# Rotation tables split over GpSimd, ScalarE and TensorE, and the whole turns of the far phases subtracted on TensorE

## The chip, the cores and the metric

The kernel runs on the 8 cores of one Trainium2 chip. Each core takes 4 of the 32 sequences and nothing is exchanged between cores. The metric is the device time of the slowest core in microseconds (us). Engines are named as the profile names them: PE is TensorE (PEld its weight loads), DVE is VectorE, ACT is ScalarE, POOL is GpSimd, and SP issues the DMAs.

## What is computed

```python
def token(log_dt, C, B, inv_A_real, A_imag):            # C is the input x, [..., 2]
    dt  = exp(log_dt)                                   # [128]
    A   = -exp(inv_A_real) + 1j * A_imag                # 64 states x 128 heads
    Cc  = B * C * (exp(A * dt) - 1.0) / A
    V   = exp(A * dt * arange(1024))                    # 1024 positions
    return 2.0 * einsum('chn,hnl->chl', Cc, V).real     # [32, 128, 1024]

def sconv(x, phazor, last):                             # inside 4 tower layers of width 128
    p = tanh(|phazor|) * exp(1j * angle(phazor))
    prog = p ** arange(L)
    return (causal convolution of x with prog + last * prog * p).real

h = token(...)
h = h + tower(layernorm(h))     # Win, 4 x (layernorm, silu, sconv, layernorm, MLP), Wout
h = h + ffn(layernorm(h))       # base matrix plus the top 2 of 8 rank-16 experts
```

## The kernel before

All engines run programs written out by hand, each in its own order; semaphores alone tie them together. On each engine the instructions run strictly in the order in which they are written, so a wait holds back everything behind it.

**Tables for the token part.** A position is split as l = 64 a + 8 b + c, so exp(A dt l) is a product of three small tables: two near ones (steps 1 and 8, eight entries each, `tab_d`) and a far one (step 64, sixteen entries, `far_d`). DVE computes dt and the pole's real part with a hand-written exponential series (lines 677 to 692), and from these `lam` (decay) and `turns` (phase per step, in whole turns). ACT then multiplies out: the magnitudes of the far table (L509), the phases `turn_n` (near, L514 and L521) and `turn_f` (far, 15 multiples, L518), the near magnitudes (L525). DVE takes the whole turns off each group of phases in two instructions, a rounding (L695) and a subtraction (L748); then ACT makes cosines and sines of it (`trigonometry`, L534 to L537, groups 0, 1, 2, where group 1 is the far table). DVE meanwhile works out the weights `w_re`, `w_im` of the input (L751 to L773), multiplies the tables by their magnitudes (`seeded`, L778) and the inputs by the weights (L786 to L792).

**Batches.** 16 batches of 8 heads follow. For each, DVE makes the operands (`sides`, L298 and L301, two instructions each, and a sum, L808), PE multiplies them (L1145, L1146), ACT moves the result out of PSUM (`evicted`, L574) and copies and squares it for the statistics (L566, L568). Three operand buffers exist: DVE's batch i waits for PE's batch i-3 (`s_kp`).

**Other work in the same time.** PE forms the column mean of the input weights (`wmean`, L1103) and the means of the wide weight matrix as its four pieces land (`column_means`, L1109), then subtracts the negated mean from the weights by adding it in PSUM (L1126, L1127). ACT negates the mean (L545), moves the column means out (L549, L550) and the centred weights (L553). POOL works out numerator and squared modulus of B/A (`nu_re`, `nu_im`, `mod`, L415 to L423) and builds the tower's rotation tables `cos_t` and `sin_t` (powers 0 to 127 of a unit phasor, 4 layers) by seven doublings (`rotation`, L407 to L410), which it then scales (`cos_s`, `sin_s`, L427, L428). The tables are first read in the tower.

After the batches come the statistics of the token part, the tower (software pipelined over 16 layer-sequence pairs), and the last part with the wide matrices.

Of the kernel before, what the change touches and what calls it, by code (L numbers as in the profile page):

```python
# [12 lines left out]
ALU = mybir.AluOpType  # L13
# [44 lines left out]
ROTATED = (0, 1, 6, 7)  # L58
PROJECTED = (4, 5, 3, 7)
# [19 lines left out]
NPOW = 7  # L79
# [52 lines left out]
def build_program(nc, x1, x2, params, vecs_in, bin_in, win_t, w1_t, w2_t, b2_in, wout_t, wcat_t, bbase_in,  # L132
                  lora_b, out):
    with ExitStack() as ctx:
        def sem(name):
            return ctx.enter_context(nc.semaphore(name))

        def held(stack, name, shape, dt=F32):
            return stack.enter_context(nc.sbuf_tensor(name, shape, dt))
# [44 lines left out]
        tmp_s = held(front, "tmp_s", [P, 4, NL, H // 2])  # L184

# [75 lines left out]
        s_tab, s_tanh = sem("t_tab"), sem("t_tanh")  # L261

# [25 lines left out]
        def vec(i):  # L288
            return vecs[:, i:i + 1]
# [52 lines left out]
        def _(pool):  # L342
# [30 lines left out]
            (r2, zero, rad, inv, cr, ci, mag, c1, c2, c3, _, _, ire, iim) = (cols[:, i] for i in range(14))  # L373
            pool.wait_ge(s_vecs, 16)
# [25 lines left out]
            def rotation(n):  # L400

                m = min(n, H - 1 - n)

                def by(part):
                    return part[:, :, n:n + 1].unsqueeze(1).broadcast_to([P, 2, NL, m])
                first = turn_t[:, :, :, 1:1 + m]
                tt(tmp_s[:, 0:2, :, 0:m], first, by(cos_t), ALU.mult)  # L407
                step(tt(tmp_s[:, 2:4, :, 0:m], first, by(sin_t), ALU.mult))
                tt(cos_t[:, :, n + 1:n + 1 + m], tmp_s[:, 0, :, 0:m], tmp_s[:, 3, :, 0:m], ALU.subtract)
                step(tt(sin_t[:, :, n + 1:n + 1 + m], tmp_s[:, 1, :, 0:m], tmp_s[:, 2, :, 0:m], ALU.add))  # L410

            b_ = par[:, A_IM]
            pool.wait_ge(s_poles, 1)
            pool.wait_ge(s_par[1], 16)
            tt(mod, a_, a_, ALU.mult)  # L415
            step(tt(na, b_, b_, ALU.mult))
            tt(mod, mod, na, ALU.add)
            tt(nu_re, par[:, B_IM], b_, ALU.mult)
            tt(nb, par[:, B_RE], a_, ALU.mult)
            tt(nu_im, par[:, B_RE], b_, ALU.mult)  # L420
            step(tt(nc_, par[:, B_IM], a_, ALU.mult))
            tt(nu_re, nu_re, nb, ALU.subtract)
            tt(nu_im, nu_im, nc_, ALU.add).then_inc(s_numer, 1)  # L423
# [75 lines left out]
        def _(act):  # L499
            a = nc.scalar.activation  # L500

            act.wait_ge(s_tab, 1)
            a(cols[:, 6], cols[:, 2], ACT.Tanh).then_inc(s_tanh, 1)
# [18 lines left out]
            ins.then_inc(s_mult, 1)  # L522
            for half in range(2):
# [6 lines left out]

            def trigonometry(group, turn, cosines, sines, sign):

                act.wait_ge(s_frac, group + 1)
# [6 lines left out]
            trigonometry(1, turn_f[:], far_d[:, 0, 1:COARSE], far_d[:, 1, 1:COARSE], SIG)  # L540
            trigonometry(2, turn_n[:, 1], tab_d[:, 0, 1], tab_d[:, 1, 1], SIG)


            act.wait_ge(s_wmean, 1)
            a(wmean[:], psum[:, 6, 0:D], ACT.Copy, scale=-1.0).then_inc(s_wneg, 1)  # L545
# [5 lines left out]

            act.wait_ge(s_wcen, 1)
            a(winm[:, :, 0:D], psum[:, 2:4, :].rearrange("p b (k d) -> p (b k) d", d=D), ACT.Copy).then_inc(s_winc, 1)  # L553
# [110 lines left out]
        def _(dve):  # L664
# [34 lines left out]
            step(ts(ex, par[:, INV_A:INV_A + 2], -87.0, 88.0, ALU.max, ALU.min))  # L699
            step(exp_whole(ex, 2))  # L700
            step(exp_whole_back(2))
            step(exp_rest(ex, 2))
            step(exp_rest_low(2))
            for i in range(len(EXP_TERMS)):
                step(exp_series(i, 2))
            step(stt(ex, eq, 1.0, es, ALU.add, ALU.mult))
            dve.wait_ge(s_par[1], 16)
            tt(psi, par[:, A_IM], dt_, ALU.mult).then_inc(s_poles, 1)
# [389 lines left out]
        def _(pe):  # L1098
# [3 lines left out]
            for k in range(A):  # L1102
                ins = mm(psum[:, 6, 0:D], over_l[:], winm[:, k, 0:D], start=(k == 0), stop=(k == A - 1))  # L1103
# [20 lines left out]
            for k in range(A):  # L1124
                o = psum[:, 2 + k // 4, k % 4 * D:(k % 4 + 1) * D]
                mm(o, ident[:], winm[:, k, 0:D], start=True, stop=False)  # L1126
                ins = mm(o, ident[:], wmean[:], start=False, stop=True)  # L1127
            ins.then_inc(s_wcen, 1)

            def batch(s):  # L1130

                pe.wait_ge(s_dvm, s + 1)
                if s == 0:

                    pe.wait_ge(w_sums, 1)
                wait(pe, s_ev, s - 3)
# [272 lines left out]
```

## Time and profile before

| What | Value |
|---|---|
| median of 3 runs | 250.42 us (250.42 to 250.52) |
| profiled execution, its own time | 250.47 us |
| its span, first to last instruction of the slowest core | 248.7 us |
| spans of the 8 cores | 247.6 to 248.7 us |
| busy: PE, DVE, ACT, POOL | 198.9, 210.6, 118.7, 102.3 us |

The profiled execution's own time is 1.77 us longer than its span; that is what lies around the instructions. Busy time of an engine is an average over stages with different limits, so each stage has to be looked at by itself.

### The profile page before, as it was taken

How to read it: one execution, taken by the hardware profiler on the slowest of the kernel's cores; microseconds unless marked ns; L12 is line 12 of the kernel's file. 1: busy time of each engine (PE TensorE's matmuls, PEld its weight loads, DVE VectorE, ACT ScalarE, POOL GpSimd, SP SyncE). 2: the span in 40 equal slices, each digit the busy share in tenths (PEclk: the TensorE clock that was granted, in tenths of full speed). 3: DMA queues.
4: the chain of work that ended last, by engine and by line, in shares of the span. 5: the costliest groups of instructions: out<-in, count | busy, mean ns of one | idle time of the engine just before them, and what ended most of it. 6: DMA issues, size and time to landing. Idle time of an engine off the chain costs nothing.

```text
span 248.7 us, 4331 instructions; the slowest of 8 cores (247.6 to 248.7 us)
## 1 busy us (share of the span) xinstructions
PE 198.9 (80%) x1526; PEld 172.3 (69%) x1526; DVE 210.6 (85%) x525; ACT 118.7 (48%) x282; POOL 102.3 (41%) x147
## 2 busy tenths in 40 slices
PE   0568307088698989966899999997999999999992
PEld 0524107088698989723678787876889989999891
DVE  4999999999999997789999889986597976695762
ACT  2499991016666565633667667774325120300100
POOL 6899993000000000145888788887314040050400
PEclk9979967759999999999999999999999999999999
DMA  5999960000000000000000000000000030201102
GB/s 103 298 331 302 342 220 0 0 3 0 3 3 0 3 0 3 1 0 3 0 1 3 1 0 3 0 1 0 4 0 3 0 84 3 86 0 53 34 0 84
DMA packets 5719, 12.27 MB, mean 49 GB/s; under 512 B 577, under 2 KB 3521, under 8 KB 5186
## 3 DMA queue, kind: packets, MB, share of 16 engines
q1 hardware_dynamic: 5698, 12.00, 15.6%
q8 instruction: 12, 0.20, 0.3%
q14 instruction: 9, 0.07, 0.1%
HBM read 9.90 MB, written 2.10 MB: 48 GB/s over the span
## 4 chain that ended last, share of the span: by engine, by line
PE 50%; DVE 39%; issue 5%; ACT 4%; DMA 1%; DVEq 0%
PE psum L1279 6%; PE psum L1281 6%; PE psum L1280 6%; PE psum L1214 6%; PE psum L1206 6%; DVE much_d L298 5%; DVE fine_d L301 5%; PE psum L1145 3%; PE psum L1146 3%; ACT zb L618 2%; PE psum L1161 2%; PE psum L1211 2%; DVE ex L692 2%; DVE res L829 2%; DVE tab_d L778 2%
## 5 line engine op out<-in xcount | busy, mean ns | idle before, releaser
L1145 PE MATMUL psum<-much_d,fine_d 128*64 128x64 f32 x256 | 33.6, 234 | 13.3 <-DVE much_d L808 13.3
L1145 PEld LDWEIGHTS psum<-much_d,fine_d 128*64 128x64 f32 x256 | 27.0, 147 | 14.5 <-DVE much_d L808 14.1
L1279 PE MATMUL psum<-wbh,xh 128*128 128x324 f32 (+1 forms) x96 | 33.4, 348 | 0.0
L1146 PE MATMUL psum<-much_d,fine_d 128*64 128x64 f32 x256 | 32.9, 232 | 0.0
L574 ACT ACTIVATE kt<-psum 64x256 f32<-64x256 f32 (+1 forms) x32 | 19.0, 594 | 29.2 <-PE psum L1146 29.0
L1281 PE MATMUL psum<-wbh,xl 128*128 128x324 f32 (+1 forms) x96 | 32.5, 338 | 0.0
L1280 PE MATMUL psum<-wbl,xh 128*128 128x324 f32 (+1 forms) x96 | 32.5, 338 | 0.0
L433 POOL TENSOR_TENSOR rsk<-rsk,powers 128x3 f32<-128x3 f32 (+1 forms) x2 | 1.4, 716 | 65.8 <-DVE rsk L822 65.8
L1146 PEld LDWEIGHTS psum<-much_d,fine_d 128*64 128x64 f32 x256 | 27.0, 148 | 0.0
L459 POOL TENSOR_TENSOR wbl<-wraw,wbh 128x580 fp32r<-128x580 f32 x16 | 24.8, 1550 | 0.0
L1109 PE MATMUL psum<-wraw,over_l 128*128 128x512 f32 (+1 forms) x48 | 19.0, 537 | 4.2 <-DMA wraw<-wcat_t 4.2
L606 ACT ACTIVATE hid<-psum,vecs 128x128 f32<-128x128 f32 x64 | 18.2, 367 | 7.5 <-PE psum L1206 7.5
L1206 PE MATMUL psum<-zb,w 128*128 128x128 f32 x128 | 18.4, 287 | 3.4 <-ACT zb L618 3.4
L298 DVE TENSOR_TENSOR much_d<-xw,far_d 128x512 f32<-128x512 f32 x32 | 20.6, 684 | 0.1
L301 DVE TENSOR_TENSOR fine_d<-tab_d 128x512 f32<-128x512 f32 x32 | 20.6, 685 | 0.0
L1206 PEld LDWEIGHTS psum<-zb,w 128*128 128x128 f32 x128 | 15.5, 191 | 6.9 <-ACT zb L618 6.9
L1281 PEld LDWEIGHTS psum<-wbh,xl 128*128 128x128 f32 x96 | 18.0, 188 | 1.4
L1279 PEld LDWEIGHTS psum<-wbh,xh 128*128 128x128 f32 x96 | 18.1, 189 | 1.3
L1280 PEld LDWEIGHTS psum<-wbl,xh 128*128 128x128 f32 x96 | 18.1, 188 | 1.3
L494 POOL TENSOR_TENSOR rso<-rso,powers 128x1 f32<-128x1 f32 x4 | 2.6, 646 | 39.5 <-DVE rso L1034 39.5
L1214 PE MATMUL psum<-w,hid 128*128 128x128 f32 x128 | 18.5, 288 | 0.0
L1214 PEld LDWEIGHTS psum<-w,hid 128*128 128x128 f32 x128 | 15.5, 191 | 1.9
(235 smaller groups left out, 512.9 us busy)
## 6 DMA issues: line engine op xcount, KB each, us to landing
wraw<-wcat_t SPq DMA_DIRECT2D x4, 1160.0 KB, 14.9
w<-w_t SPq DMA_DIRECT2D x2, 1024.0 KB
out<-h SPq DMA_DIRECT2D x8, 162.0 KB, 4.0
out<-h SPq DMA_DIRECT2D x4, 188.0 KB, 2.4
winm<-win_t SPq DMA_DIRECT2D x1, 512.0 KB, 6.7
woraw<-wout_t SPq DMA_DIRECT2D x1, 512.0 KB, 13.8
lbraw<-lora_b SPq DMA_DIRECT2D x1, 512.0 KB, 13.7
bbase<-bbase_in SPq DMA_DIRECT2D x1, 512.0 KB, 14.5
```

Source lines behind the costliest of these rows:

```text
L298: yield tt(dst.rearrange("p h (a c) -> p h a c", c=C), xw[:, part, t, :].unsqueeze(2).broadcast_to(wide_x), far[:, part, :, t].rearrange(" ...
L301: yield tt(dst.rearrange("p h (b a) -> p h b a", a=8), near[:, part, 0, t].unsqueeze(2).broadcast_to(wide_p), near[:, 1 - part, 1, t].unsq ...
L459: tt(wbl[:, k, n], wraw[:, k, n], wbh[:, k, n].bitcast(F32), ALU.subtract).then_inc(w_lo, 1)
L574: ins = a(dst, src, ACT.Copy)
L1109: ins = mm(psum[:, bank, 0:cols_.stop - cols_.start], over_l[:], wraw[:, k, cols_], start=(k == 0), stop=(k == A - 1))
L1145: mm(o, fine_d[:, s % DB, 0, h], much, start=True, stop=False)
L1146: ins = mm(o, fine_d[:, s % DB, 1, h], much, start=False, stop=True)
L1206: mm(psum[:, bank, at:at + H], w1[:, lay, f * P:(f + 1) * P], zb[:, u], start=True, stop=True).then_inc(t_w1, 1)
L1214: ins = mm(psum[:, STREAM[c], 0:D], hid[:, u, f], w2[:, lay, f], start=False, stop=(f == FC - 1), skip_group_check=True)
L1279: mm(dst, xh[:, u, k, :], wbh[:, k, o:o + n], start=(k == 0), stop=False)
L1280: mm(dst, xh[:, u, k, :], wbl[:, k, o:o + n], start=False, stop=False)
L1281: return mm(dst, xl[:, u, k, :], wbh[:, k, o:o + n], start=False, stop=(bank == 4 and k == A - 1))
```

## The change

Four edits come together.

1. DVE's series computes the exponential of log_dt alone (128 columns in place of 256); ACT takes the exponential of the pole's real part and the two squares of the modulus. POOL does the rest of the numerator first of all, ahead of its small column work.
2. Of the seven doublings POOL keeps those for 1, 2, 4 and 8. For 16, 32 and 64 ACT multiplies (`parts`), PE adds and subtracts with an identity and a negated identity (`joined`), and ACT copies the result back (`joined_out`). ACT also does the scaling. These stand between the first batches on PE and ACT.
3. DVE no longer subtracts the whole turns of the far phases. PE does it (`remainders`) by 4 matmuls with the identity and 4 with the negated identity into 4 PSUM banks, behind the second of eight column means; ACT reads the phases from PSUM.
4. ACT negates the weights' mean ahead of the near magnitudes and the sines. The `Tanh` of the phasor's radius, which ACT did first of all, moves to the place behind it.

```diff
 ROTATED = (0, 1, 6, 7)
+JOINED = 4
+WMEAN, WCEN, FRAC = 1, 1, 3
-NPOW = 7
+ON_POOL = (1, 2, 4, 8)
+ON_TENSOR = (16, 32, 64)
...
-            for k in range(NPOW):
-                rotation(1 << k)
-            scale = vecs[:, SCL:SCL + NL].unsqueeze(2).broadcast_to([P, NL, H])
-            tt(cos_s[:], cos_t, scale, ALU.mult).then_inc(s_tab, 1)
-            tt(sin_s[:], sin_t, scale, ALU.mult).then_inc(s_tab, 1)
+            for n in ON_POOL:
+                last = rotation(n)
+            last.then_inc(s_low, 1)
...
+            def parts(i):
+                n = ON_TENSOR[i]
+                m = min(n, H - 1 - n)
+                for l in range(NL):
+                    for at, part in ((0, cos_t), (2, sin_t)):
+                        ins = a(tmp_s[:, at:at + 2, l, 0:m], turn_t[:, :, l, 1:1 + m], ACT.Copy,
+                                scale=part[:, l, n:n + 1])
+                ins.then_inc(s_parts, 1)
...
+            act.wait_ge(s_low, 1)
+            parts(0)
             act.wait_ge(s_wcen, 1)
...
+            joined_out(0)
+            parts(1)
...
+                if s == 0:
+                    joined_out(1)
+                    parts(2)
+                if s == 1:
+                    joined_out(2)
+                    for tab, scaled in ((cos_t, cos_s), (sin_t, sin_s)):
+                        for l in range(NL):
+                            ins = a(scaled[:, l], tab[:, l], ACT.Copy, scale=vec(SCL + l))
+                        ins.then_inc(s_tab, 1)
...
-            step(ts(ex, par[:, INV_A:INV_A + 2], -87.0, 88.0, ALU.max, ALU.min))
-            step(exp_whole(ex, 2))
+            ts(ex, par[:, INV_A:INV_A + 2], -87.0, 88.0, ALU.max, ALU.min).then_inc(s_clamp, 1)
+            dve.wait_ge(s_clamp, 1)
+            log_dt = ex[:, 1:2]
+            step(exp_whole(log_dt, 1))
...
-                step(whole_turns(whole, turn))
-                tt(turn, turn, whole, ALU.subtract).then_inc(s_frac, 1)
+                ins = whole_turns(whole, turn)
+                if group == 1:
+                    ins.then_inc(s_whole, 1)
+                else:
+                    step(ins)
+                    tt(turn, turn, whole, ALU.subtract).then_inc(s_frac, 1)
...
+            def remainders():
+                pe.wait_ge(s_mult, 2)
+                pe.wait_ge(s_whole, 1)
+                pe.wait_ge(s_nident, 1)
+                for j in range(0, COARSE - 1, 4):
+                    n = min(4, COARSE - 1 - j)
+                    o = psum[:, FRAC + j // 4, 0:n * H]
+                    mm(o, ident[:], turn_f[:, j:j + n], start=True, stop=False)
+                    ins = mm(o, nident[:], far_d[:, 0, 1 + j:1 + j + n], start=False, stop=True)
+                ins.then_inc(s_rem, 1)
...
+                if k == 1:
+                    remainders()
             ins.then_inc(w_sum, 1)
...
+            pe.wait_ge(s_trig, 2)
+            joined(0)
...
             for s in range(BATCHES):
                 batch(s)
+                if s < 2:
+                    joined(s + 1)
```

How the instructions stand on three engines, before and now. The brackets name the semaphores that an instruction waits for.

DVE where the whole turns come off the three groups of phases (`turn_n` steps 1, `turn_f`, `turn_n` steps 8), before:

```order
L695 TENSOR_SCALAR tab_d<-turn_n 128x1024 [waits k_mult,s_const,s_dve]
L748 TENSOR_TENSOR turn_n<-turn_n,tab_d 128x1024 [waits s_dve]
L695 TENSOR_SCALAR far_d<-turn_f 128x1920 [waits k_mult]
L748 TENSOR_TENSOR turn_f<-turn_f,far_d 128x1920 [waits s_dve]
L695 TENSOR_SCALAR tab_d<-turn_n 128x1024 [waits k_mult]
L748 TENSOR_TENSOR turn_n<-turn_n,tab_d 128x1024 [waits s_dve]
```

The same place now:

```order
L745 TENSOR_SCALAR tab_d<-turn_n 128x1024 [waits k_mult,s_const,s_dve]
L805 TENSOR_TENSOR turn_n<-turn_n,tab_d 128x1024 [waits s_dve]
L745 TENSOR_SCALAR far_d<-turn_f 128x1920 [waits k_mult]
L745 TENSOR_SCALAR tab_d<-turn_n 128x1024 [waits k_mult]
L805 TENSOR_TENSOR turn_n<-turn_n,tab_d 128x1024 [waits s_dve]
```

The subtraction of the 1920 far phases is gone from DVE; its rounding stays.

ACT from the near phases to the first sines, before:

```order
L521 ACTIVATE turn_n<-base_t 128x128 x7
L525 ACTIVATE mag_n<-col 128x128 x14
L528 ACT_TABLE_LOAD
L528 ACTIVATE col<-col 128x128
L529 ACTIVATE col<-col,vecs 128x128
L534 ACTIVATE tab_d<-turn_n 128x1024 [waits k_frac]
```

And now, up to the far table's first instruction:

```order
L535 ACTIVATE turn_n<-base_t 128x128 x7
L538 ACTIVATE wmean<-psum 128x128 [waits p_wmean]
L540 ACTIVATE cols<-cols 128x4 [waits t_tab]
L543 ACTIVATE mag_n<-col 128x128 x14
L546 ACT_TABLE_LOAD
L546 ACTIVATE col<-col 128x128
L547 ACTIVATE col<-col,vecs 128x128
L555 ACTIVATE tab_d<-turn_n 128x1024 [waits k_frac]
L556 ACTIVATE tab_d<-turn_n,vecs 128x1024
L558 ACTIVATE tab_d<-tab_d,vecs 128x1024 [waits k_abs]
L555 ACTIVATE far_d<-psum 128x1920 [waits k_rem]
```

Two small instructions came in ahead of `mag_n`, and the far sines now wait for PE's remainders (`k_rem`).

PE from the second column mean on, now (before, the L1109 rows of the third column mean followed at once, and the centring, L1126, followed the eighth):

```order
L1166 MATMUL psum<-wraw,over_l 128x512
L1179 MATMUL psum<-turn_f,ident 128x512 [waits k_nident,k_whole,k_mult]
L1180 MATMUL psum<-far_d,nident 128x512
L1179 MATMUL psum<-turn_f,ident 128x512
L1180 MATMUL psum<-far_d,nident 128x512
L1179 MATMUL psum<-turn_f,ident 128x512
L1180 MATMUL psum<-far_d,nident 128x512
L1179 MATMUL psum<-turn_f,ident 128x384
L1180 MATMUL psum<-far_d,nident 128x384
L1166 MATMUL psum<-wraw,over_l 128x136 [waits s_wcat1]
```

Eight matmuls stand between the second and the third column mean; each is carried out in two passes, as every float32 matmul in this profile.

## Rows read from the trace of the kernel before

**Rows 1.** The profile page: span, DVE's busy time, and the chain that ended last by engine.

```profile
span 248.7 us, 4331 instructions; the slowest of 8 cores (247.6 to 248.7 us)
...
PE 198.9 (80%) x1526; PEld 172.3 (69%) x1526; DVE 210.6 (85%) x525; ACT 118.7 (48%) x282; POOL 102.3 (41%) x147
...
PE 50%; DVE 39%; issue 5%; ACT 4%; DMA 1%; DVEq 0%
```

**Rows 2.** Timeline of DVE, first and last group of 16 batches: start, us, engine, line.

```profile
47.66 1.29 DVE L298 TENSOR_TENSOR much_d<-xw,far_d 128x512 f32<-128x512 f32 x2
...
97.19 0.69 DVE L808 TENSOR_TENSOR much_d<-much_d 128x512 f32<-128x512 f32 x1
```

**Rows 3.** Timeline of DVE, the exponential series and what follows it.

```profile
5.41 2.72 DVE L692 SCALAR_TENSOR_TENSOR ex<-ex 128x256 f32<-128x256 f32 x6
...
8.83 0.28 DVE L709 SCALAR_TENSOR_TENSOR col<-ex 128x128 f32<-128x128 f32 x1
9.15 0.23 DVE L712 TENSOR_SCALAR col<-col 128x128 f32<-128x128 f32 x1
```

**Rows 4.** Timeline of all engines: the parameters' second DMA, a numerator instruction, and DVE beside it.

```profile
1.65 0.42 SPq L321 DMA_DIRECT2D par<-params  x1
...
14.84 0.63 POOL L421 TENSOR_TENSOR wcol<-par,ex 128x128 f32<-128x128 f32 x1
...
15.08 1.54 DVE L692 SCALAR_TENSOR_TENSOR ex<-ex 128x128 f32<-128x128 f32 x3
```

**Rows 5.** DMA issues by line: KB each, median us from issue to landing.

```profile
par<-params SPq DMA_DIRECT2D x1, 192.0 KB, 4.6
```

**Rows 6.** Timeline of ACT from the far magnitudes to the negated mean.

```profile
9.55 3.10 ACT L509 ACTIVATE mag_f<-col 128x128 f32<-128x128 f32 x15 [2.11 <-DVE col L713]
12.55 2.56 ACT L514 ACTIVATE turn_n<-col,vecs 128x128 f32<-128x128 f32 x8
...
23.38 1.28 ACT L528 ACT_TABLE_LOAD   x1
...
28.21 1.79 ACT L534 ACTIVATE far_d<-turn_f 128x1920 f32<-128x1920 f32 x1
...
33.47 1.04 ACT L534 ACTIVATE tab_d<-turn_n 128x1024 f32<-128x1024 f32 x1
...
36.49 0.25 ACT L545 ACTIVATE wmean<-psum 128x128 f32<-128x128 f32 x1
```

**Rows 7.** Timeline of all engines: DVE from the far subtraction to the batches, POOL beside it.

```profile
20.61 2.16 DVE L748 TENSOR_TENSOR turn_f<-turn_f,far_d 128x1920 f32<-128x1920 f32 x1
...
31.36 1.09 POOL L408 TENSOR_TENSOR tmp_s<-turn_t 128x504 f32<-128x504 f32 x1
31.48 1.13 DVE L773 TENSOR_TENSOR wcol<-wcol 128x128 f32<-128x128 f32 x1
...
32.53 2.28 DVE L778 TENSOR_TENSOR tab_d<-tab_d,mag_n 128x2048 f32<-128x2048 f32 x1
...
34.73 1.20 DVE L786 TENSOR_TENSOR xw<-x1s,wcol 128x512 f32<-128x512 f32 x1
...
39.99 0.69 DVE L791 TENSOR_TENSOR xw<-xw,xt 128x512 f32<-128x512 f32 x1
...
41.20 4.15 DVE L778 TENSOR_TENSOR far_d<-far_d,mag_f 128x3840 f32<-128x3840 f32 x1
45.27 2.29 DVE L778 TENSOR_TENSOR tab_d<-tab_d,mag_n 128x2048 f32<-128x2048 f32 x1
```

**Rows 8.** Timeline of PE: column means, four matmuls in eight passes.

```profile
22.08 2.45 PE L1109 MATMUL psum<-wraw,over_l 128*128 128x136 f32 x8 [0.70 <-DMA wraw<-wcat_t]
```

**Rows 9.** Stretches: PE busy (passes), granted clock (1.00 is 2.4 GHz), DMA share, GB/s.

```profile
20.00:29.00 9.00, 6.27 (x21) 1.00 0.98 312
50.90:56.80 5.90, 5.86 (x55) 0.50 0.01 3
60.30:62.50 2.20, 2.08 (x32) 1.00 0.00 0
```

More of the change, by code:

```diff
@@ L249, in build_program @@
         s_const, s_ident, s_dve, s_pool = (sem("s_" + n) for n in ("const", "ident", "dve", "pool"))
-        (s_lam, s_turns, s_base, s_mult, s_mag, s_half, s_frac, s_abs, s_trig, s_seed, s_poles, s_numer, s_quot,
+        (s_lam, s_turns, s_base, s_mult, s_mag, s_half, s_frac, s_abs, s_trig, s_seed, s_numer, s_quot,
          s_one, s_weight, s_xt, s_xw) = (
             sem("k_" + n) for n in ("lam", "turns", "base", "mult", "mag", "half", "frac", "abs", "trig", "seed",
-                                    "poles", "numer", "quot", "one", "weight", "xt", "xw"))
+                                    "numer", "quot", "one", "weight", "xt", "xw"))
         s_dq, s_dvm, s_kp, s_ev, s_evd = (sem("g_" + n) for n in ("dq", "dvm", "kp", "ev", "evd"))
@@ L261, in build_program @@
         s_tab, s_tanh = sem("t_tab"), sem("t_tanh")
+        s_clamp, s_ea, s_low, s_nident, s_parts, s_joined, s_turned, s_whole, s_rem = (
+            sem("k_" + n) for n in ("clamp", "ea", "low", "nident", "parts", "joined", "turned", "whole", "rem"))
         (t_bn, t_mv, t_xn, t_tp, t_s) = ([sem(f"t_{n}{w}") for w in "12"] for n in ("bn", "mv", "xn", "tp", "s"))
@@ L373, in _ @@
             (r2, zero, rad, inv, cr, ci, mag, c1, c2, c3, _, _, ire, iim) = (cols[:, i] for i in range(14))
+            b_ = par[:, A_IM]
+            pool.wait_ge(s_par[1], 16)
+            tt(nu_re, par[:, B_IM], b_, ALU.mult)
+            tt(nu_im, par[:, B_RE], b_, ALU.mult)
+            pool.wait_ge(s_ea, 1)
+            tt(nb, par[:, B_RE], a_, ALU.mult)
+            step(tt(nc_, par[:, B_IM], a_, ALU.mult))
+            tt(nu_re, nu_re, nb, ALU.subtract)
+            tt(nu_im, nu_im, nc_, ALU.add)
+            pool.wait_ge(s_ea, 3)
+            tt(mod, mod, na, ALU.add).then_inc(s_numer, 1)
             pool.wait_ge(s_vecs, 16)
@@ L500, in _ @@
             a = nc.scalar.activation
-            act.wait_ge(s_tab, 1)
-            a(cols[:, 6], cols[:, 2], ACT.Tanh).then_inc(s_tanh, 1)
+            act.wait_ge(s_ident, 1)
+            a(nident[:], ident[:], ACT.Copy, scale=-1.0).then_inc(s_nident, 1)
+            act.wait_ge(s_clamp, 1)
+            a(a_, a_, ACT.Exp).then_inc(s_ea, 1)
+            act.wait_ge(s_par[1], 16)
+            a(na, par[:, A_IM], ACT.Square).then_inc(s_ea, 1)
+            act.wait_ge(s_ea, 2)
+            a(mod, a_, ACT.Square).then_inc(s_ea, 1)
             act.wait_ge(s_lam, 1)
@@ L522, in _ @@
             ins.then_inc(s_mult, 1)
+            act.wait_ge(s_wmean, 1)
+            a(wmean[:], psum[:, WMEAN, 0:D], ACT.Copy, scale=-1.0).then_inc(s_wneg, 1)
+            act.wait_ge(s_tab, 1)
+            a(cols[:, 6], cols[:, 2], ACT.Tanh).then_inc(s_tanh, 1)
             for half in range(2):
@@ L529, in _ @@
             a(sn, turns, ACT.Sin, scale=vec(SIG)).then_inc(s_half, 1)
+            rest_f = psum[:, FRAC:FRAC + 4, :].rearrange("p b n -> p (b n)")[:, 0:(COARSE - 1) * H].rearrange(
+                "p (j h) -> p j h", j=COARSE - 1)
             def trigonometry(group, turn, cosines, sines, sign):
-                act.wait_ge(s_frac, group + 1)
+                act.wait_ge(*((s_rem, 1) if group == 1 else (s_frac, group // 2 + 1)))
                 a(cosines, turn, ACT.Abs).then_inc(s_abs, 1)
@@ L539, in _ @@
             trigonometry(0, turn_n[:, 0], tab_d[:, 1, 0], tab_d[:, 0, 0], NSIG)
-            trigonometry(1, turn_f[:], far_d[:, 0, 1:COARSE], far_d[:, 1, 1:COARSE], SIG)
+            trigonometry(1, rest_f, far_d[:, 0, 1:COARSE], far_d[:, 1, 1:COARSE], SIG)
             trigonometry(2, turn_n[:, 1], tab_d[:, 0, 1], tab_d[:, 1, 1], SIG)
-            act.wait_ge(s_wmean, 1)
-            a(wmean[:], psum[:, 6, 0:D], ACT.Copy, scale=-1.0).then_inc(s_wneg, 1)
             act.wait_ge(w_sum, 1)
@@ L746, in _ @@
                 dve.wait_ge(s_mult, group + 1)
-                step(whole_turns(whole, turn))
-                tt(turn, turn, whole, ALU.subtract).then_inc(s_frac, 1)
+                ins = whole_turns(whole, turn)
+                if group == 1:
+                    ins.then_inc(s_whole, 1)
+                else:
+                    step(ins)
+                    tt(turn, turn, whole, ALU.subtract).then_inc(s_frac, 1)
             dve.wait_ge(s_numer, 1)
@@ L1102, in _ @@
             for k in range(A):
-                ins = mm(psum[:, 6, 0:D], over_l[:], winm[:, k, 0:D], start=(k == 0), stop=(k == A - 1))
+                ins = mm(psum[:, WMEAN, 0:D], over_l[:], winm[:, k, 0:D], start=(k == 0), stop=(k == A - 1))
             ins.then_inc(s_wmean, 1)
@@ L1128, in _, with joined @@
             ins.then_inc(s_wcen, 1)
+            def joined(i):
+                n = ON_TENSOR[i]
+                m = min(n, H - 1 - n)
+                pe.wait_ge(s_parts, i + 1)
+                for at, first, second, matrix in ((0, 0, 3, nident), (256, 1, 2, ident)):
+                    o = psum[:, JOINED, at:at + NL * m]
+                    mm(o, ident[:], tmp_s[:, first, :, 0:m], start=True, stop=False)
+                    ins = mm(o, matrix[:], tmp_s[:, second, :, 0:m], start=False, stop=True)
+                ins.then_inc(s_joined, 1)
+            pe.wait_ge(s_trig, 2)
+            joined(0)
             def batch(s):
```

44 lines of the change are left out of this document (23 added, 21 removed).

## Prediction

> **What bounds the kernel now.** The page comes first: DVE is busy 85% of a span of 248.7 us, and in the chain that ended last PE has 50% and DVE 39% [rows 1]. That share says nothing of the stage that the change touches, which is the first 48 us and the batches behind them. So the timeline of DVE is read next. Its 16 batches run from 47.66 to 97.8 us [rows 2], 3.13 us each, and the rows between show no idle time: PE and ACT wait for DVE there, not the reverse. When the first batch starts therefore sets when the last one ends, and what is left, 151 us of statistics, tower and last part, has nothing in it that is tied to a fixed time: the DMAs carry next to nothing after the batches begin [rows 9]. One microsecond off DVE's start at 47.66 is one microsecond off the kernel, as long as PE and ACT keep up.
>
> Ahead of the batches three engines are full at once. DVE has no long wait from the series on. ACT runs without a gap from the far magnitudes at 9.55, released by DVE's `lam`, to the negated mean at 36.49 [rows 6]. And POOL's work makes DVE's longer: the last weight instruction, 128 columns, takes 1.13 us beside a POOL instruction of 1.09 [rows 7], while an instruction of the same size beside smaller POOL work takes 0.28 [rows 3]. The four input products take from 34.73 to 39.99, 1.3 each, the two sums behind them, without POOL, 0.6 each [rows 7].
>
> **The series on DVE.** Nine three-operand instructions of 256 columns follow each other at 0.45 us (2.72 for 6); at 128 columns the step from one to the next dependent one is 0.32 (8.83 to 9.15) [rows 3]. That is 1.2 us, and about 0.3, an estimate by the same ratio, for the four smaller ones of the chain: 1.5 together. Against it stands POOL's numerator, which moves from 12 to 16 us to the moment when the second parameters land, 1.65 + 4.6 = 6.2 us [rows 4, 5], so beside the end of the series. Seven instructions are left of nine. Their price is read where they stood: three series instructions of 128 columns took 1.54 there, 0.51 each [rows 4], so 0.2 more than 0.32. Five or six such instructions of DVE lie in the new place before `lam`: 1.1 us. `lam` comes 0.4 us earlier. The bounds of the 1.1 are 0 (POOL's work falls between DVE's) and 7 x 0.45 = 3.2 (each POOL instruction holds DVE up for its whole length, 0.63 at most [rows 4], about 0.45 in the mean). I take 1.1, the row of the same instructions.
>
> The last weight row shows the full wait [rows 7]. The Trainium skill, "SBUF — State Buffer", section "SBUF: two separate sides", states this as a rule: DVE with two inputs from SBUF and POOL reading SBUF exclude each other for a whole instruction. By it the 3.2 could be due, by the row of the same instructions 1.1; that rule is a rival below.
>
> **ACT up to the first sines.** All of ACT's chain behind `lam` moves 0.4 earlier, and the negated mean and the `Tanh` now stand in it ahead of the near magnitudes: 0.25 for the mean [rows 6], about as much for the `Tanh` at the most, 0.4 together as they overlap a little. The gain is used up: the first group of sines still ends at 28.2, where the far group begins now [rows 6]. The exponential and the two squares lie ahead of `lam` in ACT's idle time (2.11 us idle there [rows 6]) and cost nothing; without that cover some 0.2 each.
>
> **DVE up to the tables.** Between 20.61 and 32.53 DVE has 11.9 us of work [rows 7]. It begins 1.5 earlier, loses the far subtraction of 2.16, and the POOL work beside the last weights is gone, 0.85 or so on each of the last two alone. DVE would be ready for the first table by 19.1 + 11.9 - 2.2 - 1.7 = 27.1 or earlier; ACT's cosines come at 28.2. So ACT becomes the bound here, and 32.53 - 28.2 = 4.3 us is the gain at the first table. The rest from rows: first table 2.2 (32.53 to 34.73), four products at 0.6 instead of 1.3 (2.4 instead of 5.26), two sums 1.2, far table 4.07, near table 2.39 up to 47.66 [rows 2, 7]. 28.2 + 2.2 + 2.4 + 1.2 + 4.07 + 2.39 = 40.5. The batches begin 7.1 us earlier: 4.3 at the first table, 2.85 in the products.
>
> **The remainders on PE.** Four matmuls of 2592 columns in all, counting both passes, took 2.45 at full clock [rows 8, 9]. The remainders are 1920 x 2 matmuls x 2 passes = 7680 columns: 7.3 us. They start when DVE's far rounding is done, which ends about 1.5 earlier than the 20.6 at which the subtraction began [rows 7], so at 19.1, and end at 26.4. ACT wants them at 28.2: hidden, with 1.8 to spare. DVE wants the far sines only at 28.2 + 2.2 + 3.6 = 34.0, and ACT has them at 28.2 + 5.26 = 33.5 (28.21 to 33.47 [rows 6]), so another 0.5. Three pairs of column means (2.45 each) and the centring (4096 columns, 3.9) follow without a gap, to 37.6. Before, PE waited at this place for the negated mean of 36.49 [rows 6]; now the mean is there long before.
>
> **The rotation tables.** POOL's three largest doublings and the scaling leave POOL; that is the relief used above. ACT gets 24 products with a scale per partition, which I price at the 0.32 of the row with a bias per partition (2.56 for 8 [rows 6]); below 0.2 or above 0.64 I see no reason. After ACT's last sines (36.5) and the column means (0.7) the first eight end at 39.9, the second at about 44. DVE's first operands come at 40.5 + 3.1 = 43.7, so PE's first batch waits for neither. From there PE at 0.50 of its clock, as it was in its first batches after a wait [rows 9], takes 3.4 for a batch (5.86 for 55 passes, 32 in a batch), and 1.9 for the second join (1024 columns): 49.0. The clock is back after 5.9 us of work [rows 9], at 49.6; the second batch ends at 51. ACT has moved batch 0 out by 48.3, the join by 49.5, the last eight products by 52.1. Third join 1.9 (2016 columns), third batch 2.1 [rows 9]: 56.1. DVE's sixth batch wants its buffer at 40.5 + 5 x 3.13 = 56.2. It fits by 0.1, so up to 0.5 may be lost here. ACT's eight scalings (2.6) fall behind that and are caught up at 1.1 spare per batch.
>
> **Sum.** The profiled execution's own time is 250.47, 0.05 above the median of its runs, and 1.77 more than its span. 250.47 - 7.1 = 243.4 us. A difference of 0.2%, 0.5 us, is about what a measurement of this kernel can tell from none.
>
> **Rivals.** Early `lam`: the moved numerator costs nothing. ACT and all behind it come 1.1 earlier, 242.3. For it: POOL and DVE may alternate; against it the 0.51 [rows 4].
>
> Numerator blocks: 3.2 instead of 1.1, `lam` late, 245.5. For it the 1.13 beside 1.09 [rows 7]; against it that in the old place DVE lost far less than POOL's sum.
>
> ACT's products at 0.64: the last eight end at 54.7, the third batch at 58.7, DVE waits 2.4: 245.8. For it: two-block outputs; against it 0.32 [rows 6].
>
> Products stay at 1.3: the input products are long for their broadcast operand and not for POOL: 246.2. Against it: the batches' products have one too and take 0.65 (1.29 for 2 [rows 2]).
>
> Remainders at half clock: twice 7.3, so until 33.6; far sines at 38.9 instead of 34.0, 248.3.
>
> Half clock from the remainders through the first batches, the rival on the other side: remainders 33.6, column means 48.3, centring 56, first join and batch 60.4, second 65.7, third 72.9. DVE's sixth batch began at 63.3 before; it would begin 9.6 later, 260. It decides once the third batch ends after 63.3, that is if about half of that work runs at half clock. For it: PE pauses before the remainders, and fell to 0.50 after a wait before [rows 9]. Against it: 20 to 29 us ran at 1.00 with PE busy 6.27 of 9 [rows 9], and now there is less pause.
>
> The Trainium skill, "TensorE: Matmul & The Clock Gate", section "Part 1: The HAM clock gate", has idleness as the state of half clock and activity as what lifts it; that is the rule by which this rival would come about, and the two rows agree with it.
>
> **Chances.** Forecast 0.57 (242.8 to 244.5), early `lam` 0.09, numerator blocks 0.08, ACT's products 0.08, products stay 0.05, remainders 0.05, half clock 0.08. The last, part of the way, can end within 0.2% (0.03) or above (0.05). The range 241.8 to 246.4 leaves out the last two, 0.13. Faster 0.92, same 0.03, slower 0.05.
>
> **What would show it.** `lam` (start of the far magnitudes on ACT) at 9.1 to 9.2; remainders from 19.1 to 26.4, clock 1.00 behind the start; ACT's far cosines at 28.2, not waiting for PE; first table on DVE at 28.2 behind a wait for ACT; four products at 0.6; first batch at 40.5 with 16 batches at 3.13. A wait of DVE inside the batches for PE, a far group on ACT later than 28.5, or `lam` after 9.6 would make it wrong.

## The result and the profile after

The changed kernel takes 243.53 us (median of 4 runs, 243.51 to 243.88) against 250.42 for the kernel before: a ratio of 0.9728, 95% interval 0.9711 to 0.9745. On another chip, later, the ratio was 0.9742 (0.9729 to 0.9756). The forecast was 243.4 us. Medians and ratios leave out three runs (271.79 us of the kernel before, 257.73 and 262.04 of two versions below) in which the cores of one die showed a lower granted clock and took longer.

The profile page (PE's busy time grew, POOL's shrank; answers to [rows 1]):

```profile
span 241.7 us, 4435 instructions; the slowest of 8 cores (240.5 to 241.7 us)
...
PE 207.4 (86%) x1566; PEld 177.1 (73%) x1566; DVE 200.7 (83%) x524; ACT 128.9 (53%) x321; POOL 86.2 (36%) x131
...
PE 56%; DVE 21%; ACT 16%; issue 4%; DMA 1%; DVEq 0%
```

DVE's share of the last chain fell from 39% to 21% and ACT's rose from 4% to 16%. The timeline of DVE on core 1, the slowest, shows where (start, us, engine, line; in brackets the idle time before and what ended it):

```profile
3.39 0.29 DVE L749 TENSOR_SCALAR ex<-par 128x256 f32<-128x256 f32 x1 [3.39 <-DMA par<-params]
...
5.29 2.46 DVE L742 SCALAR_TENSOR_TENSOR ex<-ex 128x128 f32<-128x128 f32 x6
...
8.67 0.54 DVE L762 SCALAR_TENSOR_TENSOR col<-ex 128x128 f32<-128x128 f32 x1
...
18.13 1.16 DVE L745 TENSOR_SCALAR far_d<-turn_f 128x1920 f32<-128x1920 f32 x1 [0.30 <-ACT turn_f L532]
19.88 0.69 DVE L745 TENSOR_SCALAR tab_d<-turn_n 128x1024 f32<-128x1024 f32 x1 [0.59 <-ACT turn_n L535]
...
25.36 0.29 DVE L817 SCALAR_TENSOR_TENSOR wcol<-col 128x128 f32<-128x128 f32 x1 [1.43 <-ACT col L547]
...
27.81 0.28 DVE L830 TENSOR_TENSOR wcol<-wcol 128x128 f32<-128x128 f32 x1
28.45 2.29 DVE L835 TENSOR_TENSOR tab_d<-tab_d,mag_n 128x2048 f32<-128x2048 f32 x1 [0.37 <-ACT tab_d L558]
30.66 0.68 DVE L843 TENSOR_TENSOR xw<-x1s,wcol 128x512 f32<-128x512 f32 x1
...
40.85 1.29 DVE L305 TENSOR_TENSOR much_d<-xw,far_d 128x512 f32<-128x512 f32 x2
...
90.39 0.69 DVE L865 TENSOR_TENSOR much_d<-much_d 128x512 f32<-128x512 f32 x1
```

DVE now waits for ACT four times ahead of the first table (0.30, 0.59, 1.43, 0.37 us). The last weight instruction takes 0.28 where it took 1.13 [rows 7], the input products 0.6 from start to start where they took 1.3, and the first batch starts at 40.85 instead of 47.66 [rows 2]. The 16 batches keep their 3.13 us and DVE waits for nothing between them, so the 6.81 us gained at the first batch are nearly the whole gain: the span shrank by 7.0.

The timeline of ACT (answers to [rows 6]):

```profile
9.65 3.10 ACT L523 ACTIVATE mag_f<-col 128x128 f32<-128x128 f32 x15 [3.33 <-DVE col L766]
...
19.65 0.31 ACT L538 ACTIVATE wmean<-psum 128x128 f32<-128x128 f32 x1
19.86 0.18 ACT L540 ACTIVATE cols<-cols 128x4 f32<-128x4 f32 x1
19.94 3.48 ACT L543 ACTIVATE mag_n<-col 128x128 f32<-128x128 f32 x14
...
28.26 1.75 ACT L555 ACTIVATE far_d<-psum 128x1920 f32<-128x1920 f32 x1
...
37.10 1.81 ACT L575 ACTIVATE tmp_s<-turn_t 128x32 f32<-128x32 f32 x8
...
49.52 2.43 ACT L575 ACTIVATE tmp_s<-turn_t 128x126 f32<-128x126 f32 x8
```

The far group starts at 28.26, right behind the first sines, without a wait for PE. The timeline of PE shows why, and its stretches show the clock (columns as in [rows 9], with PEld, DVE, ACT and POOL busy between PE and the clock):

```profile
19.44 1.73 PE L1179 MATMUL psum<-turn_f,ident 128*128 128x512 f32 x2
...
25.95 0.81 PE L1180 MATMUL psum<-far_d,nident 128*128 128x384 f32 x2
26.60 6.70 PE L1166 MATMUL psum<-wraw,over_l 128*128 128x136 f32 x24
...
44.13 0.47 PE L1233 MATMUL psum<-much_d,fine_d 128*64 128x64 f32 x2 [4.00 <-DVE much_d L865]
```

```profile
14.00:26.60 12.60, 11.64 (x25) 5.58 (x26) 9.83 (x21) 12.57 (x48) 9.12 (x27) 1.00 0.96 314
...
44.00:48.00 4.00, 3.87 (x33) 3.75 (x34) 3.96 (x8) 0.15 (x1) 0.00 (x0) 0.50 0.00 0
48.00:50.00 2.00, 2.00 (x25) 1.88 (x26) 1.97 (x4) 1.92 (x5) 0.00 (x0) 0.98 0.00 0
```

On this core the remainders run from 19.44 to 26.6 at 2.4 GHz (1.00). After the pause of 4.00 us PE's first batch runs at 1.2 GHz (0.50), and the clock is back by 48 to 50. Other cores differ. On core 3 the remainders run at half clock for part of the time, as on core 0 (0.79):

```profile
19.44:26.60 7.16, 7.16 (x14) 3.05 (x14) 5.16 (x12) 7.13 (x23) 4.04 (x12) 0.76 0.96 309
```

They end at 27.35 on core 0 and at 27.63 on core 3. ACT begins the far group there at 27.82 and 28.10, still without a wait, but with 0.5 us to spare.

### The profile page after: what moved, and what is told of

Same layout as the page of the kernel before. It is cut to its first block, busy times and chain, and to the rows that moved or that the text cites. A ratio compares the mean times of both kernels' runs of the same rounds, so it can differ in the third digit from the quotient of the medians.

```text
span 241.7 us, 4435 instructions; the slowest of 8 cores (240.5 to 241.7 us)
## 1 busy us (share of the span) xinstructions
PE 207.4 (86%) x1566; PEld 177.1 (73%) x1566; DVE 200.7 (83%) x524; ACT 128.9 (53%) x321; POOL 86.2 (36%) x131
## 4 chain that ended last, share of the span: by engine, by line
PE 56%; DVE 21%; ACT 16%; issue 4%; DMA 1%; DVEq 0%
PE psum L1369 6%; PE psum L1371 6%; PE psum L1370 6%; PE psum L1304 6%; PE psum L1296 6%; PE psum L1233 4%; PE psum L1234 4%; ACT zb L668 3%; PE psum L1249 2%; PE psum L1301 2%; DVE res L886 2%; DVE far_d L835 2%; DVE much_d L305 2%; PE psum L1261 2%; DVE fine_d L308 2%
## 5 line engine op out<-in xcount | busy, mean ns | idle before, releaser
L1233 PE MATMUL psum<-much_d,fine_d 128*64 128x64 f32 x256 | 32.5, 230 | 4.8 <-DVE much_d L865 4.7
L1234 PE MATMUL psum<-much_d,fine_d 128*64 128x64 f32 x256 | 31.9, 228 | 0.0
L1233 PEld LDWEIGHTS psum<-much_d,fine_d 128*64 128x64 f32 x256 | 26.1, 143 | 6.2 <-DVE much_d L865 5.4
L1234 PEld LDWEIGHTS psum<-much_d,fine_d 128*64 128x64 f32 x256 | 26.2, 144 | 0.0
L1166 PE MATMUL psum<-wraw,over_l 128*128 128x512 f32 (+1 forms) x48 | 19.1, 547 | 2.5 <-DMA wraw<-wcat_t 2.5
```

Source lines behind the costliest of these rows:

```text
L1166: ins = mm(psum[:, bank, 0:cols_.stop - cols_.start], over_l[:], wraw[:, k, cols_], start=(k == 0), stop=(k == A - 1))
L1233: mm(o, fine_d[:, s % DB, 0, h], much, start=True, stop=False)
L1234: ins = mm(o, fine_d[:, s % DB, 1, h], much, start=False, stop=True)
```

## The experiments

The page shows one core. The start of DVE's first batch was therefore read on all eight cores of each kernel's profile, and the table gives its mean beside the time. Kernels are compared by their ratios to the kernel before, since that ran between 250.4 and 250.8 us on the chips used; the half-width of each interval is 0.0013 to 0.0026, that is 0.3 to 0.65 us.

| Kernel | ratio | us | first batch, mean of 8 cores |
|---|---|---|---|
| before | 1 | 250.42 | 47.54 |
| changed | 0.9728, 0.9742 | 243.53, 244.27 | 40.46, 40.54 |
| subtraction back on DVE | 0.9737 | 244.24 | 40.54 |
| series and numerator back | 0.9787 | 245.47 | 41.81 |
| mean negated late | 0.9717 | 243.75 | 40.36 |
| without the split | 0.9925 | 248.80 | 45.63 |
| split alone | 0.9765 | 244.72 | 41.93 |
| near turns on DVE | 0.9693, 0.9681 | 243.24, 242.72 | 39.28, 39.20 |
| near turns and subtraction on DVE | 0.9768 | 244.63 | 41.43 |
| near turns on DVE, chunks 1, 6, 7, 8 | 0.9727 | 243.90 | 39.13 |
| near turns on DVE, chunks 1, 5, 6, 8 | 0.9685 | 242.90 | 39.27 |

**The subtraction back on DVE** (edit 3 undone):

```diff
-                if group == 1:
-                    ins.then_inc(s_whole, 1)
-                else:
-                    step(ins)
-                    tt(turn, turn, whole, ALU.subtract).then_inc(s_frac, 1)
+                step(whole_turns(whole, turn))
+                tt(turn, turn, whole, ALU.subtract).then_inc(s_frac, 1)
...
-                if k == 1:
-                    remainders()
```

> The changed kernel with DVE subtracting the far phases' whole turns again; PE forms no remainders. Theory (ACT's chain of phases, magnitudes and sines sets when DVE's first table starts; DVE waits 0.3, 0.6, 1.4 and 0.4 us in the front): the 2.2 us go into these waits, first batch at most 0.2 later than the 40.85 of the changed kernel, 243.5 to 243.8 us. Rival (DVE's own work still sets the start): 2.2 us later, 245.7.

The first batch starts within 0.1 us of the changed kernel's and the ratios overlap. The theory held. DVE of core 1:

```profile
18.83 2.16 DVE L801 TENSOR_TENSOR turn_f<-turn_f,far_d 128x1920 f32<-128x1920 f32 x1
...
28.00 2.29 DVE L831 TENSOR_TENSOR tab_d<-tab_d,mag_n 128x2048 f32<-128x2048 f32 x1 [0.37 <-ACT tab_d L558]
```

The 2.16 us are back, the waits of 0.59 and 1.43 are gone, and the last wait for ACT is the same 0.37. TensorE's remainders save DVE time that it spends waiting.

**The series and the numerator back** (edit 1 undone):

```diff
-            step(exp_whole(log_dt, 1))
+            step(exp_whole(ex, 2))
...
-            a(a_, a_, ACT.Exp).then_inc(s_ea, 1)
...
-            pool.wait_ge(s_ea, 3)
-            tt(mod, mod, na, ALU.add).then_inc(s_numer, 1)
```

> The changed kernel with the exponential series on 256 columns again and the numerator on POOL behind its column work, no exponential or squares on ACT. Theory: what counts is when DVE releases ACT's far magnitudes, which comes 0.3 to 0.4 us later, and all of ACT's chain with it: 243.9. Rival (DVE's work sets the start): the whole 1.5 us of the longer series come back, 245.0.

The first batch came 1.3 us later and the time rose by about as much, three times what the theory gave. `lam` explains 0.4 of it: from DVE's first instruction to ACT's far magnitudes it took 6.64 us against 6.26 (means of eight cores). The rest lies behind: from the far magnitudes to the far phases (`turn_f`) ACT takes 6.19 to 6.43 us, and 5.36 on every core of the changed kernel. Two further releases by DVE lie there, of `turns` and of `base_t`, which the theory had left out. Timeline of all engines, core 0:

```profile
12.16 0.49 DVE L734 TENSOR_SCALAR ex<-ex 128x128 f32<-128x128 f32 x1
12.53 0.45 POOL L429 TENSOR_TENSOR wcol<-par,ex 128x128 f32<-128x128 f32 x1
12.68 0.44 DVE L769 TENSOR_TENSOR col<-col 128x128 f32<-128x128 f32 x1
...
13.16 2.57 ACT L521 ACTIVATE turn_n<-col,vecs 128x128 f32<-128x128 f32 x8 [0.50 <-DVE col L769]
```

With POOL's numerator beside it, DVE's work between `lam` and `turns` takes 0.44 to 0.49 an instruction, and ACT, done with the far magnitudes, waits 0.50 for `turns`. By these rows the two moves together gain 0.4 ahead of `lam` and about twice that behind it, where the numerator used to stand; no run took the series and the numerator apart.

**The mean negated late** (edit 4 undone in part; the `Tanh` stays where the change put it):

```diff
-            act.wait_ge(s_wmean, 1)
-            a(wmean[:], psum[:, WMEAN, 0:D], ACT.Copy, scale=-1.0).then_inc(s_wneg, 1)
             act.wait_ge(s_tab, 1)
...
             trigonometry(2, turn_n[:, 1], tab_d[:, 0, 1], tab_d[:, 1, 1], SIG)
+            act.wait_ge(s_wmean, 1)
+            a(wmean[:], psum[:, WMEAN, 0:D], ACT.Copy, scale=-1.0).then_inc(s_wneg, 1)
```

> The changed kernel with the weights' mean negated behind the sines, as before the change. Theory: ACT's chain to the first sines is 0.2 us shorter, so 243.3; the centring on PE moves from 33.1 to about 36.7 and still ends well ahead of the first batch. Rival (the early mean is what frees PE for the first join and batch): PE's first join comes 4 us later and the third batch is late for DVE's sixth, 244.5 or more.

The first batch starts 0.1 to 0.2 us earlier, as expected; the ratio is lower by 0.0011 to 0.0025, less than the two intervals together. PE centres the weights later here, so the pause ahead of its first batch is 0.98 us and not 4.00. The clock is at 0.50 during the centring (38 to 40), behind a wait of 3.82 us for the mean, and at 2.4 GHz in the first batches (stretches of core 1):

```profile
44.00:48.00 4.00, 4.00 (x59) 3.77 (x57) 3.96 (x8) 3.30 (x11) 0.00 (x0) 1.00 0.00 0
```

That the time hardly moves shows that half clock in the first batches of the changed kernel costs little: DVE waits for PE on no core here, and in the changed kernel's two profiles on one core, once, for 0.17 us.

**Without the split** (edit 2 undone, the rest kept):

```diff
-            for n in ON_POOL:
-                last = rotation(n)
-            last.then_inc(s_low, 1)
+            for n in ON_POOL + ON_TENSOR:
+                rotation(n)
...
+            tt(cos_s[:], cos_t, scale, ALU.mult).then_inc(s_tab, 1)
+            tt(sin_s[:], sin_t, scale, ALU.mult).then_inc(s_tab, 1)
```

> The changed kernel with the rotation tables built on POOL alone again, all seven doublings and the scaling, and no join on TensorE. Theory (POOL's large doublings lengthen DVE's weight instructions and the four input products, and the split takes that away): the weights take about 5 us instead of 2.7, the products about 1.2 each instead of 0.65, and the first batch starts near 45.3 instead of 40.8: about 247.9 us. Rival (POOL's work costs DVE nothing once ACT is the bound, and the products are long for their broadcast operand): the first batch stays at 40.8 and the time at 243.5 us.

The first batch comes 5.1 us later than in the changed kernel and the time rises by 4.6 to 4.9. The theory held, with 45.6 for the first batch where it had 45.3. Timeline of all engines, core 0:

```profile
28.95 1.09 POOL L427 TENSOR_TENSOR tmp_s<-turn_t 128x504 f32<-128x504 f32 x1
29.05 1.13 DVE L814 TENSOR_TENSOR wcol<-wcol 128x128 f32<-128x128 f32 x1
...
31.64 2.28 DVE L821 TENSOR_TENSOR tab_d<-tab_d,mag_n 128x2048 f32<-128x2048 f32 x1
31.64 3.17 POOL L434 TENSOR_TENSOR cos_s<-turn_t,vecs 128x512 f32<-128x512 f32 x1
33.84 1.52 DVE L829 TENSOR_TENSOR xw<-x1s,wcol 128x512 f32<-128x512 f32 x1
34.78 1.49 POOL L435 TENSOR_TENSOR sin_s<-turn_t,vecs 128x512 f32<-128x512 f32 x1
35.28 1.53 DVE L830 TENSOR_TENSOR xt<-x2s,wcol 128x512 f32<-128x512 f32 x1
36.73 0.68 DVE L831 TENSOR_TENSOR xw<-x2s,wcol 128x512 f32<-128x512 f32 x1
```

The two engines take turns by whole instructions. DVE's table takes its usual 2.28 and POOL's scaling 3.17, twice its twin's 1.49 that follows beside shorter DVE rows (1.09 beside still shorter ones in the kernel before, core 0 below); then DVE's products take 1.5 each until POOL is through at 36.27, and 0.68 from then on. The Trainium skill, "SBUF — State Buffer", section "SBUF: two separate sides", states this as an exclusive lock of the shared port pair for a whole instruction, and these rows agree with it. They also show how to read POOL's rows: their length holds POOL's own waits, so adding up POOL's durations overstates what DVE loses.

**The split alone** (the kernel before with edit 2 only):

```diff
-            for k in range(NPOW):
-                rotation(1 << k)
...
+            for n in ON_POOL:
+                last = rotation(n)
+            last.then_inc(s_low, 1)
...
```

> The kernel before with the split of the rotation tables alone: the series at its old width, POOL's numerator in its old place, the far subtraction on DVE and the negated mean behind the sines. Theory (POOL's doublings are the largest single cost and the other edits mostly uncover the same wait of DVE for ACT): first table near 29.5, first batch near 41.9, about 244.9 us, so 5.5 of the 7 us from this edit alone. Rival (the gains add up, and the split has only its share, the products): about 247.5 us.

Both numbers of the theory were met: first table at 29.7 on core 0, first batch at 41.93 in the mean, 244.72 us. This edit alone gives 5.6 of the 7.0 us at the first batch. The theory's reason was not met. DVE waits for ACT on no core ahead of the first table, which starts 0.45 to 1.08 us after ACT has gone on to the far group (0.2 in the changed kernel). With the split alone DVE's own work therefore still sets that start, and the other edits take work off DVE until ACT sets it. ACT's own chain is shorter in the changed kernel, too; its timeline on core 0 shows the delay that edit 1 takes away:

```profile
12.93 2.59 ACT L524 ACTIVATE turn_n<-col,vecs 128x128 f32<-128x128 f32 x8 [0.26 <-DVE col L770]
16.19 3.11 ACT L528 ACTIVATE turn_f<-base_t 128x128 f32<-128x128 f32 x15 [0.67 <-DVE base_t L780]
```

ACT waits 0.93 us for DVE's `turns` and `base_t` here, and on no core in the changed kernel.

**The near turns on DVE** (a further step: ACT no longer multiplies out the second near phases, DVE does it in one instruction):

```diff
-            for j in range(1, NEAR):
-                ins = a(turn_n[:, 1, :, j], base_t[:, 0], ACT.Copy, scale=float(j))
-            ins.then_inc(s_mult, 1)
...
+                    step(tt(turn_n[:, 1], base_t[:, 0].unsqueeze(2).broadcast_to([P, H, NEAR]),
+                            iota8[:].unsqueeze(1).broadcast_to([P, H, NEAR]), ALU.mult))
```

> The changed kernel with the second group of near phases (seven products on ACT, 1.64 us) made by one DVE instruction of 1024 columns against the iota, behind the far rounding. Theory (ACT bounds the front): ACT's sines come 1.6 us earlier, DVE's weights are ready 1.4 earlier, first batch at 39.4, 242.1. Rival (DVE bounds the front): the added 1.1 us on DVE make it 244.6.

The first batch moved by 1.2 us in the mean, where 1.4 were expected (39.4 against 40.85). The ratio, 0.9693, was 0.0035 below the first one of the changed kernel, 0.9 us, with the kernels on different chips. As that left open whether some of the gain had been lost later, both were run again on one chip:

> The changed kernel once more, on the same chip as the next two, so that they are compared directly: 243.5 us, ratio to the kernel before 0.9728.

> The version in which DVE multiplies out the second near turns, beside the changed kernel on the same chip. If its gain stands: 0.6 to 0.9 us under the changed kernel. If the earlier ratio was the chip's: within 0.2 us of it. Between 98 and 110 us some cores fall to half clock, others not.

There they stand 1.5 us apart by their ratios (244.27 and 242.72), more than the 0.6 to 0.9 expected. The gain stands, and no loss behind the first batch is shown: from the first batch to the end the mean over eight cores was 200.8 and 201.0 us in the changed kernel's two profiles and 201.5 and 200.8 in this version's two. DVE of core 6 in the second run:

```profile
18.84 1.23 DVE L801 TENSOR_TENSOR turn_n<-base_t,iota 128x1024 f32<-128x1024 f32 x1
...
26.77 2.28 DVE L835 TENSOR_TENSOR tab_d<-tab_d,mag_n 128x2048 f32<-128x2048 f32 x1
```

No wait for ACT is left ahead of the first table on this core, and on four others only one of 0.34 for `turn_f`: DVE is the bound again. No kernel of the study is faster.

The spare time of PE's remainders is used up here. In each of the two profiles ACT waits for them on three cores, for 0.17 to 1.41 us; ACT of core 6 in the first run:

```profile
27.76 1.77 ACT L551 ACTIVATE far_d<-psum 128x1920 f32<-128x1920 f32 x1 [1.41 <-PE psum L1180]
```

The granted clock was 0.50 there from 19 to 22 us, while the remainders ran. DVE then waited 0.23 us for the far sines; no other core of the sixteen shows such a wait.

**The same with the subtraction back on DVE**, the edit of the first experiment on top of this version:

> The version in which ACT no longer multiplies out the second near turns (DVE does it in one instruction), with the far subtraction back on DVE. Theory (in the changed kernel the subtraction on DVE is hidden because DVE waits for ACT; here DVE is the bound, so it costs its full length): first batch 2.1 later than in the version it is made from, about 245.3 us. Rival (still hidden, or TensorE's remainders give nothing in any version): about 243.2 us.

The first batch starts 2.2 us later than without it, and the ratio is 0.0075 to 0.0087 higher, 1.9 to 2.2 us. The theory held: the same 8 matmuls that are worth nothing in the changed kernel are worth the whole subtraction once ACT is faster (core 0, without a wait for ACT):

```profile
19.04 2.21 DVE L801 TENSOR_TENSOR turn_f<-turn_f,far_d 128x1920 f32<-128x1920 f32 x1
...
29.11 2.28 DVE L836 TENSOR_TENSOR tab_d<-tab_d,mag_n 128x2048 f32<-128x2048 f32 x1
```

**Column-mean chunks moved** (the near-turns version with another split of the late column means):

```diff
-LATE_CHUNKS = (1, 4, 6, A)
+LATE_CHUNKS = (1, 6, 7, A)
```

> The version in which ACT no longer multiplies out the second near turns, with two of the late column-mean chunks moved ahead of the first transposed block (chunk limits 1, 6, 7, 8 instead of 1, 4, 6, 8), where TensorE idled about 2 us on every core and then ran at a lower granted clock on some. Theory (that idle time is what cost this version part of its earlier start): the clock of 101 to 107 us stays at 1.00 on all cores, about 242.3 us against 243.2. Rival (the clock there is set by something else, or the moved chunks are late for the transposes): 243.2 us or above.

The theory fell: on seven of the eight cores the clock fell somewhere between 101 and 115 us. On core 6 it held until 107 us and then fell for longer. PE now pauses longer between the transposes, where the moved chunks used to be (1.23 and 1.50 us ahead of `scan_c`, against 0.37 and 0.64 without the move). That these pauses are the cause is argued and not shown, as core 4 has the same ones and stayed at 1.00. Stretches of core 6:

```profile
107.00:110.00 3.00, 1.50 (x7) 1.22 (x6) 2.93 (x10) 1.43 (x3) 1.99 (x4) 0.71 0.00 0
110.00:115.00 5.00, 5.00 (x22) 4.40 (x21) 4.29 (x13) 2.37 (x7) 4.31 (x5) 0.50 0.00 0
```

The first batch is unchanged and the ratio 0.0034 to 0.0046 higher, about 1 us; the first of these lies just inside the two intervals together, the second just outside. One chunk moved instead of two:

> The same version with one late column-mean chunk moved ahead of the first transposed block (limits 1, 5, 6, 8). Theory, formed after the two-chunk version fell (moved work only moves the pause of TensorE behind the transposes, where the lower clock costs more): between the two versions, 0.2 to 0.5 us above the one with limits 1, 4, 6, 8. Rival (a pause of about 1 us at either place keeps the clock at 1.00 on all cores): 0.3 to 0.6 us below it.

The ratio is the same as with no chunk moved (0.9685 against 0.9681). The rival fell, as four cores dropped to half clock for a time and nothing was gained; the theory's 0.2 us lies within the intervals and is not shown. Some cores fall to half clock between 101 and 115 us and others do not, in nearly every version, in the changed kernel too (cores 4 and 6). What such a short fall costs could not be separated from the scatter of 0.5 to 1 us between cores.

## Why the prediction was right, and where it missed

**What bounds the kernel.** Right. The span follows the first batch: 200.7 us from there to the end before (mean of eight cores), 200.8 and 201.0 after. The first batch moved by 7.0 to 7.1 in the mean over the cores, as predicted. In the profiled cores it was 6.81 (40.85 against 40.5): the first parameters landed at 3.39 there and at 2.96 in the core profiled before. That 0.43 has nothing to do with the change, as the mean over eight cores is 3.0 in both kernels.

**Series and numerator.** The sum up to `lam` was right: 6.26 us from DVE's first instruction against 6.59, 0.33 earlier where 0.4 was forecast. Read from the span's start, ACT's far magnitudes began at 9.65, past the 9.6 that the prediction named as a sign of being wrong; the later parameters account for it. The price of the numerator came out as taken, 1.07 against 1.1, but with luck in its parts: the nine DVE instructions from 5.29 to 9.24 took 3.95 where 0.32 each gives 2.88. That is 0.12 more on each of nine, not 0.2 on five or six; POOL began at 5.73, not at 6.2. The 3.2 of the rival, every row of POOL counted in full, was not paid; that the rows hold POOL's own waits, as in the version without the split, would account for it, though no run took the numerator apart. The worth of the edit was misread. "All of ACT's chain behind `lam` moves 0.4 earlier" left out that ACT has two further releases, `turns` and `base_t`, that the numerator's old place delayed. Core 1, from which all rows came, shows no wait there, though its far phases started 5.64 us behind the far magnitudes, 0.28 more than now. Six of the other seven did have one before, as on core 0 of the kernel before:

```profile
13.35 2.58 ACT L514 ACTIVATE turn_n<-col,vecs 128x128 f32<-128x128 f32 x8 [0.49 <-DVE col L726]
```

So edit 1 is worth 1.3 us within the changed kernel, three times the 0.4. This is the step of the prediction that missed most.

**ACT up to the first sines.** Right in its end, 28.26 against 28.2, and that is partly luck. The chain began 0.5 late, at 9.65, and took 18.61 us where the forecast needs 19.05 (9.15 to 28.2). The mean and the `Tanh` took 0.29 (19.65 to 19.94) against 0.4, and the far phases came 0.28 sooner behind the far magnitudes, the release left out above.

**DVE up to the tables.** ACT is the bound, as predicted, but by 0.37 us and not by the 1.1 of "ready by 27.1 or earlier". That step summed DVE's work and missed a wait of 1.43 for ACT's `col`, the sines that the weights need. It cost the sum nothing, since ACT's chain set the end, but it hid that ACT was the bound twice over.

**Where the gain lies.** 4.3 at the first table and 2.85 in the products was nearly right for the profiled core (4.1 and 2.7) and not for most others. On five of the eight cores of the kernel before, core 0 among them, DVE lost the time to POOL in the weights and the products were already short:

```profile
33.95 1.09 POOL L428 TENSOR_TENSOR sin_s<-turn_t,vecs 128x512 f32<-128x512 f32 x1
34.06 1.13 DVE L773 TENSOR_TENSOR wcol<-wcol 128x128 f32<-128x128 f32 x1
35.11 2.28 DVE L778 TENSOR_TENSOR tab_d<-tab_d,mag_n 128x2048 f32<-128x2048 f32 x1
37.31 0.68 DVE L786 TENSOR_TENSOR xw<-x1s,wcol 128x512 f32<-128x512 f32 x1
```

There 7.1 lies at the first table (35.11 to 28.02) and nothing in the products. The sum is nearly the same on every core (first batches from 47.27 to 47.95 before); only the place differs. The rival that the products are long for their broadcast operand falls with either row.

**The remainders.** Right on core 1: 19.44 to 26.6 against 19.1 to 26.4, at full clock, hidden. That they remove 2.16 us of DVE's work is true and worth nothing here. The half-clock rivals fell as forecasts of the time, since ACT's far group waited for PE on no core. But half clock did come on cores 0 and 3 (0.79 and 0.76), and of the 1.8 us to spare 0.5 was left there.

**The rotation tables.** ACT's products take 0.23 to 0.30 each (1.81 and 2.43 for 8), not 0.32. PE's half clock from the pause on came as worked out. The return came earlier than the forecast 49.6 on most cores: core 1 shows 0.95 from 48 to 49, and only core 0 was still below full clock from 49 to 50 (0.59). On core 1 the third batch's last matmul starts at 55.70 and ends at 56.0 against 56.1. DVE's sixth batch waited only on core 0:

```profile
56.34 1.29 DVE L305 TENSOR_TENSOR much_d<-xw,far_d 128x512 f32<-128x512 f32 x2 [0.17 <-PE psum L1234]
```

That agrees with "it fits by 0.1".

By edit, from the means of the first batch: the split 5.6 (47.54 to 41.93), the series and numerator 1.3, the subtraction 0.0, the early mean -0.1 to -0.2. Together 6.7 to 6.8 of the 7.0 to 7.1. They need not add up, as the split is measured on the kernel before and the others by taking them out of the changed one; taken out in the same way, the split is worth 5.1. The move of the `Tanh` has no run of its own.

## What to carry to other kernels

When two engines contend, look for the same work on several cores before placing the loss: here the profiled core lost it in one stage and most others in the stage ahead, and one wait that mattered did not show on it at all. An edit that takes work off an engine that then waits is worth nothing until the engine it waits for is made faster; try the two together before dropping either. Moving work into an idle gap opens a gap where the work came from, as the moved chunks showed. Spare time read on one core can be gone on another: of the remainders' 1.8 us, 0.5 was left on two cores.

## What the runs showed of the hardware

DVE and POOL, both on operands in SBUF, took turns by whole instructions, and the waiting engine's row grew: POOL's scaling of 128x512 took 3.17 us beside DVE's 2.28, 1.49 and 1.09 beside shorter DVE rows; DVE's product took 1.52 beside POOL's scaling and 0.68 without it.

ACT took 1.75 us for a pass over the 1920 far phases in PSUM and 1.79 for the same pass over SBUF [rows 6].

PE's clock fell to half on some cores and not on others for the same program and the same pause: in the changed kernel, behind a pause of 2.09 us on both cores, 101 to 104 and 104 to 107 us showed 0.85 and 0.58 on core 4 and 1.00 twice on core 0.
